# VectorE sums three of eight half blocks from a transposed copy, the D·u term rides as a fifth word, the output bias moves to GpSimd

**Trace summary.** How to read it: one execution, slowest core, us unless ns; L and a number is a source line. 1 busy time by engine, 2 the same in 40 slices (tenths; PEclk the granted TensorE clock), 3 DMA queues, 4 the chain that set the end, 5 groups by cost and what they waited for, 6 DMA issues and landing times. The chain is left out here.

```text
span 1386.9 us, 15489 instructions; the slowest of 8 cores (1376.7 to 1386.9 us)
## 1 busy us (share of the span) xinstructions
PE 1187.9 (86%) x5854; PEld 776.4 (56%) x5854; DVE 1055.7 (76%) x1003; ACT 635.3 (46%) x1031; POOL 818.1 (59%) x458
## 2 busy tenths in 40 slices
PE   3246999999999999999999999999999994888524
PEld 1113655765675666566656665675666663675312
DVE  2945979897887898789878897887888862435686
ACT  3045457356634853584457356634753411312213
POOL 0256659766955885598559666955796650121420
PEclk8567999999999999999999999999999997798655
DMA  8013003000500030022003000400030001400000
GB/s 257 30 57 142 1 17 129 24 25 9 167 0 16 32 121 1 17 79 74 1 17 135 18 16 1 152 1 1 32 122 1 0 31 45 162 1 1 0 1 15
DMA packets 23178, 67.61 MB, mean 49 GB/s; under 512 B 4672, under 2 KB 11584, under 8 KB 17472
## 3 DMA queue, kind: packets, MB, share of 16 engines
q1 hardware_dynamic: 23104, 66.63, 14.0%
HBM read 61.12 MB, written 5.51 MB: 48 GB/s over the span
## 5 line engine op out<-in xcount | busy, mean ns | idle before, releaser
L832 POOL TENSOR_TENSOR m_h<-m_h,m_c_b 128x1024 f32<-128x1024 f32 x256 | 602.8, 2362 | 280.3 <-DVE m_h L918 279.3
L918 DVE TENSOR_TENSOR_SCAN m_h<-m_dA,m_bu 128x1024 f32<-128x1024 f32 x256 | 577.4, 2274 | 46.0 <-PE m_bu L454 30.6
L686 ACT ACTIVATE m_dA<-m_delta,m_a_neg 128x504 f32<-128x504 f32 x512 | 332.5, 706 | 348.4 <-DVE m_h L918 346.3
L479 PE MATMUL m_y<-m_h,m_ident 128*128 128x256 f32 x1536 | 381.3, 391 | 0.0
L479 PEld LDWEIGHTS m_y<-m_h,m_ident 128*128 128x128 f32 x1536 | 280.7, 191 | 98.8 <-issue 62.2
L454 PE MATMUL m_bu<-m_diag,m_duT 64*128 64x256 f32 x2048 | 292.8, 405 | 23.6 <-DVE m_h L918 23.4
L454 PEld LDWEIGHTS m_bu<-m_diag,m_duT 64*128 64x128 f32 x2048 | 177.6, 187 | 154.8 <-issue 106.8
L935 DVE TENSOR_REDUCE m_reduced<-m_h 128x256 f32<-128x1024 f32 x64 | 125.3, 1957 | 0.0
L926 DVE TENSOR_TENSOR m_sz<-m_y,m_sz 128x512 f32<-128x512 f32 x32 | 22.1, 692 | 82.3 <-PE m_y L479 82.2
L894 POOL TENSOR_TENSOR m_delta<-m_delta,m_abs_log 128x512 f32<-128x512 f32 x32 | 41.7, 1303 | 44.5 <-DVE m_abs_log L970 44.5
L597 PE MATMUL m_bank_q<-m_w_out,m_sz 128*128 128x256 f32 x256 | 60.7, 380 | 1.7 <-DVE m_xtok L986 0.9
(11 more groups left out here) (290 smaller groups left out, 1314.9 us busy)
## 6 DMA issues: line engine op xcount, KB each, us to landing
m_c_b<-c_scr SPq DMA_DIRECT2D x32, 1024.0 KB, 4.8
m_xg<-in_xT SPq DMA_DIRECT2D x8, 512.0 KB, 3.6
m_xtok<-in_x SPq DMA_DIRECT2D x8, 512.0 KB, 5.9
m_cg<-in_cT SPq DMA_DIRECT2D x8, 512.0 KB, 3.9
w_ternary<-m_c_b SPq DMA_DIRECT2D x2, 1024.0 KB, 3.9
t_w<-w_ternary SPq DMA_DIRECT2D x2, 1024.0 KB, 12.4
b_tern<-w_quantised SPq DMA_DIRECT2D x1, 1536.0 KB, 9.9
m_w_in<-in_w_in SPq DMA_DIRECT2D x1, 1024.0 KB, 7.2
```

The costliest lines, as they stand in the source:

```text
L479: last = nc.tensor.matmul(out, ident[:], h[:, s % H_RING, :, n, :].rearrange("p (b q) t -> p b q t", b=2), start=False, stop=(m % 8 == 7 a ...
L686: nc.scalar.activation(dA[:, block_no % DA_RING, :, n, 1:].rearrange("p (r q) t -> p q r t", q=2), delta[:, k % DELTA_RING, :].rearrange(" ...
L832: nc.gpsimd.tensor_tensor(h[:, s % H_RING], h[:, s % H_RING], c_b[:, nq].rearrange("p n (s t) -> p s n t", t=SEQ)[:, half * 4:half * 4 + 4 ...
L918: nc.vector.tensor_tensor_scan(h[:, s % H_RING].rearrange("p s n t -> p (s n t)"), dA[:, block_no % DA_RING, half * 4:half * 4 + 4].rearra ...
```

**Old kernel.**

- time, median of 3 runs: 1386.77 us
- the profiled execution: 1388.72 us
- its span, slowest core (the others from 1376.7 us): 1386.9 us
- TensorE (PE) busy: 1187.9 us, 86%
- VectorE (DVE) busy: 1055.7 us, 76%
- GpSimd (POOL) busy: 818.1 us, 59%
- ScalarE (ACT) busy: 635.3 us, 46%

**Reference program.**

```python
def step(state, inp):
    d_t, b_t, c_t, u_t = inp
    dA = jnp.exp(d_t[..., None] * A)
    state = dA * state + (d_t * u_t)[..., None] * b_t[:, None, :]
    y_t = jnp.einsum('bdn,bn->bd', state, c_t)
    return (state, y_t)
...
last_state, ys = jax.lax.scan(step, init, xs)
y = ys.transpose(1, 2, 0) + D[None, :, None] * xc
y = y * jax.nn.silu(z)
out = jnp.einsum('bdl,ed->ble', y, W_out) + b_out
```

**Modification.** GpSimd writes three of eight weighted half blocks (m % 8 of 1, 4 and 6, before: 1 and 5) into a new buffer `h_turned`, in which the four states of a token lie side by side in rows of five words. ScalarE writes `D * u` into the fifth word of two of them (1 and 4), and VectorE reduces four or five neighbouring words. TensorE's diagonal product for D and its bias product are gone; GpSimd adds the bias to `xtok` once in each group. The gate of a chunk is placed one slot later (`DVE_Y`), and a slot of `h` is free for the scan when it has been weighed, where it used to wait for the reduction.

```diff
--- before.py
+++ after.py
@@ -260,7 +260,6 @@
         w_h = sb("w_h", [P, 2, P])
         ident = sb("ident", [P, P])
         ident2 = sb("ident2", [P, SEQ])
-        diag_d = sb("diag_d", [P, CI, P])
         b_out = sb("b_out", [P, DM])
         conv_w = sb("conv_w", [P, CI, KC])
         conv_b = sb("conv_b", [P, CI])
@@ -283,6 +282,7 @@
         small = sb("small", [P, GT], BF16)
         square_bias, small_bias = sb("square_bias", [P, 1]), sb("small_bias", [P, 1])
         red = sb("reduced", [P, 2, GT // 2])
+        h_turned = sb("h_turned", [P, 2, SG // 2, SEQ, QN + 1])
         delta = sb("delta", [P, DELTA_RING, GT])
         du = sb("du", [P, 2, GT])
         duT = sb("duT", [P, 3, QT, P])
...
@@ -330,7 +330,8 @@
             line(cg[:], "k t"), [bu[n // 2][:, n % 2 * GT:(n % 2 + 1) * GT] for n in range(4)])
 
 
-        REDUCED = (1, 5)
+        REDUCED = (1, 4, 6)
+        SKIPPED = (1, 4)
         PE_IN, ACT_IN, DVE_CONV, ACT_TANH, DVE_U = (0, 4, 8, 12), (1, 5, 9, 13), (1, 5, 9, 13), (3, 7, 11, 15), (3, 7, 11, 15)
         PE_Z, ACT_Z, DVE_Z = (1, 12, 14, 17), (2, 13, 15, 18), (2, 13, 15, 18)
         PE_DT, ACT_DT, PE_BC, ACT_BC = (17, 18), 19, (18, 19), 20
@@ -340,8 +341,9 @@
         POOL_DU_OWN, PE_DU_OWN, ACT_DU_OWN = {2: 0, 3: 3}, {2: 10, 3: 14}, {2: 10, 3: 14}
         POOL_DIAG = (23, 27, 29, 31)
 
-        DVE_Y = (10, 18, 26, 2)
+        DVE_Y = (11, 19, 27, 3)
         PE_OUT, DVE_OUT, DVE_STATS = (5, 6, 8, 9), (6, 6, 9, 9), (7, 7, 10, 10)
+        POOL_BIAS = 3
         DVE_MEAN, POOL_ROOT, DVE_SHIFT, ACT_NORM = 11, 12, 14, (14, 16, 17, 18)
         PE_C, ACT_C = (22, 24), (22, 24)
         PE_X1, ACT_X1 = (26, 28), (26, 28)
@@ -464,10 +466,6 @@
                         if k:
 
                             pe.wait_ge(gated, k)
-                        else:
-
-                            pe.wait_ge(diagd_ready, 1)
-                        nc.tensor.matmul(y[:], diag_d[:, c, :], u[:, k % U_RING, :], start=True, stop=False).then_inc(skip_added, 1)
                     if m % 8 in REDUCED:
 
                         pe.wait_ge(reduced, reduced_up_to(s) + 1)
@@ -477,7 +475,7 @@
                         pe.wait_ge(weighed, s + 1)
                         for n in range(QN):
                             last = nc.tensor.matmul(out, ident[:], h[:, s % H_RING, :, n, :].rearrange("p (b q) t -> p b q t", b=2),
-                                                    start=False, stop=(m % 8 == 7 and n == QN - 1))
+                                                    start=(m % 8 == 0 and n == 0), stop=(m % 8 == 7 and n == QN - 1))
                     last.then_inc(summed, 1)
 
                 def inputs(g, e):
@@ -594,8 +592,8 @@
                             pe.wait_ge(post_sum, 4 * i + 2)
                         out = bank_q[:, q % 2 * DM:(q % 2 + 1) * DM]
                         for c in range(CI):
-                            nc.tensor.matmul(out, sz[:, (4 * i + c) % SZ_RING, q * P:(q + 1) * P], w_out[:, c, :], start=(c == 0), stop=False)
-                        nc.tensor.matmul(out, ident[:], b_out[:], start=False, stop=True).then_inc(out_ready, 1)
+                            last = nc.tensor.matmul(out, sz[:, (4 * i + c) % SZ_RING, q * P:(q + 1) * P], w_out[:, c, :], start=(c == 0), stop=(c == CI - 1))
+                        last.then_inc(out_ready, 1)
                     if m in PE_C:
                         hd = PE_C.index(m)
                         if hd == 0:
@@ -687,6 +685,15 @@
                                              delta[:, k % DELTA_RING, :].rearrange("p (q r t) -> p q r t", q=2, t=SEQ)[:, :, :, 1:],
                                              ACT.Exp, scale=a_neg[:, c, nq * QN + n:nq * QN + n + 1]).then_inc(dA_ready, 1)
 
+                def skip(s):
+                    j, m = divmod(s, SLOTS)
+                    k, at = CI * j + m // 8, reduced_up_to(s)
+                    if at >= 2:
+
+                        act.wait_ge(reduced, at - 1)
+                    nc.scalar.activation(h_turned[:, at % 2, :, :, QN].rearrange("p (b q) t -> p b q t", b=2), half_of(u[:, k % U_RING, :], m % 2),
+                                         ACT.Copy, scale=d_skip[:, m // 8:m // 8 + 1]).then_inc(skip_added, 1)
+
                 def copy_du(k, bank):
                     act.wait_ge(duT_ready, k + 1)
                     if k >= 3:
@@ -808,6 +815,8 @@
                             weights.free(act)
                             act.wait_ge(a_ready, 1)
                         decays(s)
+                        if 0 <= j < NG and m % 8 in SKIPPED:
+                            skip(s)
                         if 0 <= j < NG:
                             scan_piece(j, m, i)
                         if i >= 0:
@@ -829,7 +838,14 @@
                         pool.wait_ge(cb_in[nq], 16 * (j + 1))
 
                     pool.wait_ge(scanned, s + 1)
-                    nc.gpsimd.tensor_tensor(h[:, s % H_RING], h[:, s % H_RING],
+                    into = h[:, s % H_RING]
+                    if m % 8 in REDUCED:
+                        at = reduced_up_to(s)
+                        if at >= 2:
+
+                            pool.wait_ge(reduced, at - 1)
+                        into = h_turned[:, at % 2, :, :, 0:QN].rearrange("p s t n -> p s n t")
+                    nc.gpsimd.tensor_tensor(into, h[:, s % H_RING],
                                             c_b[:, nq].rearrange("p n (s t) -> p s n t", t=SEQ)[:, half * 4:half * 4 + 4], ALU.mult).then_inc(weighed, 1)
 
                 def multiply_du(k):
@@ -858,8 +874,6 @@
                 nc.gpsimd.memset(s_acc[:], 0.0)
                 pool.wait_ge(rest_in, 16 * 9)
                 nc.gpsimd.tensor_tensor(ident2[:], ident[:, 0:SEQ], ident[:, SEQ:], ALU.add).then_inc(ident2_ready, 1)
-                nc.gpsimd.tensor_tensor(diag_d[:], ident[:].unsqueeze(1).broadcast_to([P, CI, P]), d_skip[:].unsqueeze(2).broadcast_to([P, CI, P]),
-                                        ALU.mult).then_inc(diagd_ready, 1)
                 pool.wait_ge(ident2_ready, 1)
                 for j in range(-1, NG + 1):
                     g, i = j + 1, j - 1
@@ -872,6 +886,9 @@
                             for c in (2, 3):
                                 if m == POOL_DU_OWN[c]:
                                     multiply_du(4 * j + c)
+                        if i >= 0 and m == POOL_BIAS:
+                            pool.wait_ge(xtok_in, 16 * i + 16)
+                            nc.gpsimd.tensor_tensor(xtok[:], xtok[:], b_out[:].unsqueeze(1).broadcast_to([P, QT, DM]), ALU.add).then_inc(biased, 1)
                         if i >= 0 and m == POOL_ROOT:
 
                             pool.wait_ge(stats_ready, 4 * i + 4)
@@ -912,7 +929,7 @@
 
                         gone = s - H_RING
                         if gone % 8 in REDUCED:
-                            dve.wait_ge(reduced, reduced_up_to(gone) + 1)
+                            dve.wait_ge(weighed, gone + 1)
                         else:
                             dve.wait_ge(summed, gone + 1)
                     nc.vector.tensor_tensor_scan(h[:, s % H_RING].rearrange("p s n t -> p (s n t)"),
@@ -932,7 +949,11 @@
                     if at >= 2:
 
                         dve.wait_ge(summed, reduced_slot(at - 2) + 1)
-                    nc.vector.tensor_reduce(red[:, at % 2].rearrange("p (s t) -> p s t", t=SEQ), h[:, s % H_RING].rearrange("p s n t -> p s t n"),
+                    terms = QN
+                    if s % 8 in SKIPPED:
+                        dve.wait_ge(skip_added, 2 * (s // 8) + SKIPPED.index(s % 8) + 1)
+                        terms = QN + 1
+                    nc.vector.tensor_reduce(red[:, at % 2], h_turned[:, at % 2, :, :, 0:terms].rearrange("p s t n -> p (s t) n"),
                                             AX.X, ALU.add).then_inc(reduced, 1)
 
                 def pre_piece(g, m):
@@ -954,7 +975,7 @@
                         dve.wait_ge(th_ready, k + 1)
                         if k >= U_RING:
 
-                            dve.wait_ge(skip_added, k - U_RING + 1)
+                            dve.wait_ge(skip_added, 2 * (k - U_RING + 1))
                         nc.vector.scalar_tensor_tensor(u[:, k % U_RING, :], bank[:], 1.0, hv[:, k % 2, :], ALU.add, ALU.mult).then_inc(u_ready, 1)
 
                     if m in DVE_DELTA:
@@ -980,7 +1001,7 @@
                     for q in range(QT):
                         if m == DVE_OUT[q]:
                             if q == 0:
-                                dve.wait_ge(xtok_in, 16 * i + 16)
+                                dve.wait_ge(biased, i + 1)
 
                             dve.wait_ge(out_ready, 4 * i + q // 2 * 2 + 2)
                             nc.vector.tensor_tensor(xtok[:, q, :], bank_q[:, q % 2 * DM:(q % 2 + 1) * DM], xtok[:, q, :], ALU.add).then_inc(post_sum, 1)
```

(8 more changed lines are left out.)

**Forecast.** TensorE was taken to bound the scan, VectorE binding jointly after the change. Of some 95 us saved on TensorE about half is lost to waits: 1387 - 47 = 1340 us, range 1308 to 1375 us.

**After the run.** Slower: a run takes 3.6% more time than it did.

The kernel got slower: 1436.91 us against 1386.62 us, ratio 1.0361 with a 95% interval of 1.0341 to 1.0381. The profiled execution took 1437.46 us, its slowest core (core 6) had a span of 1435.7 us.

What follows compares the result with a forecast made beforehand.

Steps and rivals of the forecast that it cites:

- The gate's new place: Before the gate, VectorE's wait for TensorE (43.1 us in 600 us) shrinks with the gate a slot later.
- The clock: In the scan's middle, TensorE was read as busy 147.69 of 150 us at full granted clock.
- TensorE's savings: In the scan, sums save 41 us, D products 36 us, bias products 19 us; together some 95 us of about 1030.
- about half of the saving lost to waits: Two engines nearly full with two PSUM buffers between them: about half of the 95 us is lost to waits.
- VectorE's price: VectorE's 32 more reductions, 64 of 96 reading 1280 words: 94 us more at old speed, about 11 at neighbouring-word speed.
- ScalarE's small copies: On ScalarE, the small copies fall into idle time, as does GpSimd's bias addition.
- The way to a slower time: GpSimd's five-word-stride writes and five-word reductions run slow (3 us each), over 120 us on VectorE: about 1400 us; slower, chance 0.09.

**Why the prediction was wrong.**

- **The gate's new place (the step that failed).** The gate is VectorE's product of the bank `y` with `sz`; only behind it may TensorE write sums of the next chunk into `y`. The prediction took its move to a later slot as a small gain: VectorE had waited 43.1 us in 600 us for TensorE before it, and a slot later it would wait less. It does wait less, 3.4 us in the whole span. But the prediction asked only who waits before the gate, not who waits behind it. TensorE can be at that point as soon as the scan of the slot before is done; the gate now comes after one more scan (2.28 us) and a reduction (1.46 us), and at the longest of the waits also after two more operations (0.70 and 0.74 us) and VectorE's own wait of 2.07 us for ScalarE. 24 waits of up to 4.9 us followed, 77.3 us in all, where the kernel before had none. This is the main cause of the measured outcome: with the gate alone put back, the new kernel took 1354.67 us, 2.2% faster than before, and with the gate alone moved later, the old kernel took 1497.95 us, 8.0% slower.
- **The clock (left out).** The prediction read full granted clock in the middle of the scan and kept it. After most of the long gaps TensorE ran for some microseconds at half clock (the profile's granted clock 0.50, or 1.2 GHz), eight matmuls in 3.78 us where they take 1.99; 54.7 us of clock are missing between 210 and 1060 us. With TensorE kept busy through the waits by repeated products, the clock was 1.00 again in the middle of the scan and the time 1400.97 us, 36 us less than without them. The Trainium skill ("TensorE: Matmul & The Clock Gate", section "HAM oscillation — how this bites in real kernels") counts the loss as half of the time spent at the low level; 54.7 us of missing clock are about 109 us at 1.2 GHz, and by that, an estimate, they cost 55 us. The run with the repeated products gave 36 us of time back; 5.2 us of clock were still missing in it, and its added products took 8 us more than the waits they filled, so it bears out the size of this estimate, not its exact figure.
- **TensorE's savings (right as work).** 95 us of products were to go. 322 matmuls are gone, and with the gate put back the kernel gained 32 us. TensorE's busy time fell by 70 us there (1187.9 to 1117.8), some of its products ran at a lower clock (17.0 us were missing), and its wait for scans rose from 23.4 to 58.9 us. The prediction had about half of the saving lost to waits between two nearly full engines. That was right in kind (in the middle of the scan TensorE was busy for 143.30 of 150 us, VectorE for 134.75) and too small: 63 of 95 us were lost, part of them to the clock, which the prediction did not have. 1354.67 us lies in the predicted range of 1308 to 1375, with only the gate's place undone.
- **VectorE's price (right, at the cheap end).** The forecast was 11 to 94 us more. Reductions over neighbouring words took 1193 ns for 1024 and 1458 ns for 1280, against 1957 ns for 1024 at a stride of 64: 131.5 us for 96, only 6 us more than 125.3 us for 64. ScalarE's small copies (64 of 753 ns) were to fall into idle time. With the gate put back the scan waited 5.2 us for ScalarE's decays, where it was 8.7 before the change, but VectorE's wait for ScalarE's `abs_log` rose from 50.9 to 62.2 us; no run tells whether the copies have a part in that. The Trainium skill ("SBUF — State Buffer", the box on cachelines in "Door 1: The DMA port swizzle") says that float32 accesses stay at full bandwidth up to a stride of four words and pay beyond it. The trace agrees as to the direction for VectorE's reads (1957 against 1193 ns), and no run here tries the strides between; GpSimd's writes at a stride of five words, beyond that limit, show next to no price (2374 against 2363 ns).
- **The way to a slower time (wrong mechanism).** It was to be slow strided writes and slow five-word reductions. GpSimd's writes took 2374 ns against 2363 in place, and the reductions were fast. The slower time came by an edit of one line that adds or takes away no work.

**What to carry to other kernels.**

An operation that frees a buffer has two neighbours: whoever it waits for, and whoever waits for it. Before it is moved later in its queue, count what then stands ahead of it (everything of the slots between, with its waits) and compare with what the waiting engine has left to do; here at least one scan and one reduction (3.7 us) stood against little more than the next `bu` products (1.1 us). In this kernel a gap in TensorE's work cost more than its length, since the work behind it ran at half clock for a while, and the schedule that let VectorE wait instead was the cheaper of the two. And test the placement by itself when a change touches both the work and the order: here the work was worth -2.2% and the order +6.1%.

**What the runs showed of the hardware that I had not expected.**

Gaps of 3.7 to 4.9 us in TensorE's work were nearly all followed by products at about half speed (eight matmuls in 3.78 us for 1.99 us), gaps of 2.5 to 2.8 us by 2.8 to 3.6 us for the same eight, and the granted clock was back at 0.98 or more within about 10 us of the gap's end. The gaps did not all count alike: one of 3.67 us was followed by 2.76 us, one of 3.18 us by the full 1.99 us. Repeated products that compute nothing new gave back 36 us, although they are 61.6 us of added work. A VectorE reduction over four words side by side takes 0.61 of the time of one over four words at a stride of 64 (1193 against 1957 ns), and writing float32 at a stride of five words cost GpSimd next to nothing (2374 against 2363 ns).
